# A three-layer decoder kernel on one core: the order of steps between batches, and the loads and splits of the opening

## The chip, the cores and the metric

The kernel runs on one core of one Trainium2 chip, as one launch. The metric is the device time of that core in microseconds (us), all four batches and all three layers.

## The reference, cut to what matters

Three layers over x of shape (4, 1024, 512), in float32:

```python
# layer 1, self attention, 16 heads of 32
aperture, expression = sigmoid(x @ Wa + ba), sigmoid(x @ We + be)
p = softmax((x @ Wi) heads @ (x @ Wo) heads.T / sqrt(32))
a = p * aperture[query] * expression[key]; a = a / (a.sum(-1) + 1e-8)
c = a @ (x @ Wv) heads, each head rotated and scaled by constants of its own
x1 = layernorm(x + c @ Wout)
# layer 2, cross attention with a mask: queries from x1, keys and values from ctx
x2 = layernorm(x1 + softmax(mask(q @ k.T / sqrt(32))) @ v @ Wo + bo)
# layer 3, sixteen gated heads of 64, causal
out = layernorm(x2 + experts(x2))
```

The softmax subtracts each query's largest score, so every score tile is computed twice: once for its maximum, once for the exponential.

## The kernel before, in words

One function (L298) builds the two attention layers as lists of steps, and every engine walks the same list (L549 SyncE, L696 GpSimd, L847 TensorE, L1006 ScalarE, L1269 VectorE) and does its part of each step, waiting on semaphores whose counts come from the list. The order of the list is thus the order on every engine, and it is written out by hand in `pair_steps` (L50) and `section_steps` (L121). There are five sections: the opening (L304: None, then layer 0), a loop over three batches of layer 1, the last batch of layer 1 going over to layer 2, a loop over three batches of layer 2, and its last. Layer 1 is called unmasked here (att 0) and layer 2 masked (att 1). The third layer follows as a function of its own and is not touched.

A batch has eight pairs of heads. Pair p takes 8 key blocks kt. In a block TensorE computes four score units `st` (L931; masked ones add the mask by a second matmul, L934), ScalarE takes the exponential of each (L1133), and one block later TensorE multiplies the result with V and with ones or gates (`pv`, L873). Between them stand `sm` units, two matmuls of 512 columns (L890) whose row maxima VectorE takes (L1369, masked L1365), for a later pair: `MAXIMA` (L38) says how many in each block. When a pair's sixteen maxima are there, `mneg` transposes them (L898), ScalarE copies them (L1076) and issues a DMA of the row into the pair's stacked operand (L1080), and the pair's first `st` waits for it (L926). Steps due in a block are held in `due` and put behind the second two score units of the next (L80, L89, L91). `stack` steps (L577) are six DMAs of SyncE that bring one pair's rows of Q and K into that operand.

Between two batches stand: V's eight units (L947), context tiles `ct` split into two parts by ScalarE and GpSimd (L1057, L811), eight `out` units (L976), K's and Q's eight units each (L936), transposes `xt` of the finished rows (L988), the first pair's sixteen maxima, its row and its stack. Every unit is 12 matmuls (`parts`, L827), as each float32 operand is split into a rounded part and a rest, three products for each of four tiles. Units of the kinds in L35 take turns in two PSUM banks, and those in L36 in two wider ones. Splits are made by GpSimd (L682) or, where `fast` (L310) says so, by ScalarE (L1015) and VectorE (L1307). Inputs and weights pass through a staging buffer of two slots (L383, L553 to L576). The last pair's normalization is seven `norm` steps on VectorE in masked sections (L1383), one each behind V's units (L155, L156). Key masks (8 to 15) are made from int32 by VectorE (L1320) out of two staging slots; `mload` n waits for mask n - 2 (L621). In masked sections they stand behind V's units (L166), in the section that goes over to layer 2 at the places of `mask_places` (L112). `vsum` (L787) adds V's rows on GpSimd under K's units; `CS` (L970) takes their mean. The gates `EX` (L956) run through exponential, sum and a reciprocal on 32 x 512 (L1350) for each half, then `AP` transposes them (L962).

In the opening (L148 to L151) SyncE first issues eleven small constant loads (L535 to L546), for which TensorE, GpSimd, ScalarE and VectorE wait, then input and V's weights chunk by chunk through the two slots; GpSimd splits the input; K's weights are loaded behind V's units (L169) and split by GpSimd (L187 to L189). TensorE waits for all chunks of both before `EX` and V (L958, L950).

```python
for n in range(1 if att == 0 else 7):
    tail[n + 1].append(("norm", PAIRS - 1, n))
...
steps += with_maxima(fill, (3, 3, 3, 3, 2, 2))
assert not first
steps += [("mneg", 0), ("stack", 1)] + last
```

## Time and profile before

| | us |
|---|---|
| median of 3 runs | 4500.99 |
| lowest, highest | 4493.58, 4504.22 |
| the profiled execution, its time | 4493.35 |
| its span, first to last instruction | 4491.5 |

The mean granted TensorE clock over the span is 0.964 of full. All durations in the prediction come from that one execution. A row of a timeline has the start in us from the span's start, the length in us, the engine, line, operation, names of output and inputs, shape and count, and in brackets how long the engine had been idle before it and who ended that. Rows merge instructions of one kind that follow each other; a name with q (POOLq, DVEq) is an engine's sequencer, whose drain or semaphore released the wait. Lengths of matmuls are modelled, so starts are the better measure.

### The profile page before, as it was taken

The page shows a single profiled execution, that of the slowest core. Times are in us where ns is not written, and L with a number is a line of the kernel's source. Part 1 is how long each engine was busy: PE and PEld are TensorE (multiplying, and loading weights), DVE is VectorE, ACT ScalarE, POOL GpSimd, SP SyncE. Part 2 cuts the span into 40 slices and gives each one's busy share as a digit, 9 for nine tenths or more (in the row PEclk, how much of TensorE's full clock was granted, in tenths as well). Part 3 has the DMA queues.
Part 4 walks back from the last instruction along what each step waited for, and adds up shares of the span by engine and source line. Part 5 has one row for each costly group of instructions (what it writes and reads, how often), then busy time and mean ns, then how long its engine had stood idle before and what let it go on. Part 6 is the DMA issues. An engine that isn't in the chain of part 4 may idle for free. (4 is left out here: it accounts for less than half of the span.)

```text
span 4491.5 us, 65447 instructions
## 1 busy us (share of the span) xinstructions
PE 4094.5 (91%) x20596; PEld 2374.2 (53%) x20596; DVE 2557.7 (57%) x4092; ACT 1704.6 (38%) x3114; POOL 1800.2 (40%) x1263
## 2 busy tenths in 40 slices
PE   4899989989999999899989988998998599999998
PEld 3543744364446436443644364436443477777776
DVE  2564456446534655576567566756674555565554
ACT  1355145425443553344234424442444322222222
POOL 2223122222241224476357535754664244444343
PEclk8999999999998999999999999999999799999998
DMA  2321232132213224322422333223220300000000
GB/s 82 73 50 48 71 93 59 53 85 65 56 51 94 52 62 150 85 43 72 141 67 43 90 127 76 53 94 119 57 43 20 139 27 27 27 29 30 29 29 12
DMA packets 136375, 294.68 MB, mean 66 GB/s; under 512 B 19856, under 2 KB 37904, under 8 KB 136016
## 3 DMA queue, kind: packets, MB, share of 16 engines
q1 hardware_dynamic: 125520, 272.93, 22.5%
q10 hardware_dynamic: 10496, 17.31, 1.1%
q8 instruction: 183, 3.00, 0.3%
q14 instruction: 176, 1.44, 0.1%
HBM read 145.74 MB, written 43.25 MB: 42 GB/s over the span
## 5 line engine op out<-in xcount | busy, mean ns | idle before, releaser
L1133 ACT ACTIVATE probs_a<-half_a 128x512 f32<-128x512 f32 x2048 | 1120.8, 595 | 976.7 <-PE half_a L934 451.0
L931 PE MATMUL half_a<-stack_a 97*128 97x512 f32 x2048 | 874.0, 485 | 75.1 <-DMA stack_a<-mrow_a 36.5
L1369 DVE TENSOR_REDUCE mx_a<-wide_a 128x1 f32<-128x1024 f32 x512 | 601.3, 1219 | 548.3 <-PE wide_a L890 542.3
L1365 DVE CUSTOM_DVE_ANT_0 wide_a<-wide_a,mask_q_a 128x1024 f32<-128x1024 f32 x512 | 619.5, 1245 | 289.3 <-PE wide_a L890 278.4
L890 PE MATMUL wide_a<-stack_a 96*128 96x512 f32 x2048 | 674.3, 438 | 61.3 <-DVE mx_a L1369 31.0
L931 PEld LDWEIGHTS half_a<-stack_a 97*128 97x128 f32 x2048 | 377.3, 194 | 633.1 <-ACT probs_a L1133 326.3
L779 POOL TENSOR_TENSOR psums_a<-psums_a,probs_a 128x1024 f32<-128x1024 f32 x232 | 559.7, 2432 | 144.2 <-ACT probs_a L1133 121.3
L1758 PE MATMUL work_e<-w_in_e,x_e 128*128 128x512 f32 x2304 | 573.9, 401 | 17.7 <-DVEq L2014 10.3
L873 PE MATMUL acc_a<-probs_a,v_a 128*32 128x512 f32 x4096 | 553.0, 610 | 3.1 <-ACT u_a L1104 3.0
L890 PEld LDWEIGHTS wide_a<-stack_a 96*128 96x128 f32 x2048 | 386.0, 196 | 230.7 <-DVE mx_a L1369 57.0
L1758 PEld LDWEIGHTS work_e<-w_in_e,x_e 128*128 128x128 f32 x2304 | 429.7, 191 | 119.4 <-issue 20.3
L934 PE MATMUL half_a<-mask_k_a,eye_a 128*128 128x512 fp8e5 x1024 | 406.0, 397 | 0.0
L1726 POOL TENSOR_TENSOR weighted_e<-weighted_e 128x512 f32<-128x512 f32 (+2 forms) x288 | 242.0, 840 | 187.4 <-DVEq L2041 148.5
L873 PE MATMUL acc_a<-probs_a,e_one_a 128*2 128x512 f32 x2048 | 271.5, 597 | 0.0
L934 PEld LDWEIGHTS half_a<-mask_k_a,eye_a 128*128 128x128 fp8e5 x1024 | 100.5, 98 | 229.2 <-issue 198.1
L831 PE MATMUL half_a<-w_a,ct_a 128*128 128x512 f32 x768 | 191.8, 410 | 27.6 <-POOLq L812 25.4
L831 PE MATMUL half_a<-stack_a,wkv_a 128*128 128x512 f32 x768 | 187.5, 402 | 16.9 <-POOLq L720 9.3
L743 POOL MEMSET stack_a<- 1x2048 f32 x16 | 28.8, 1800 | 432.1 <-PE half_a L831 431.1
L2036 DVE TENSOR_TENSOR weighted_e<-work_e,rw_e 128x512 f32<-128x512 f32 x192 | 132.7, 691 | 109.2 <-PE work_e L1758 63.9
L1758 PE MATMUL work_e<-w_out_e,mixed_t_e 128*128 128x512 f32 x768 | 187.4, 400 | 3.6 <-DVEq L2086 3.6
L831 PE MATMUL half_a<-wkv_a,stack_a 128*128 128x512 f32 x768 | 184.9, 400 | 4.7 <-DVE v_a L1330 3.8
L831 PE MATMUL half_a<-stack_a,w_a 128*128 128x512 f32 x768 | 183.4, 392 | 4.5 <-DVEq L1288 3.0
(238 smaller groups left out, 4558.9 us busy)
## 6 DMA issues: line engine op xcount, KB each, us to landing
stack_a<-qk_a SPq DMA_DIRECT2D x336, 256.0 KB, 4.9
y_a<-x SPq DMA_DIRECT2D x8, 2048.0 KB, 8.8
x<-y_a SPq DMA_DIRECT2D x8, 2048.0 KB, 7.5
mstage_a<-mask SPq DMA_DIRECT2D x32, 512.0 KB, 4.3
mstage_a<-mask_t SPq DMA_DIRECT2D x32, 512.0 KB, 4.1
stage_a<-x_t SPq DMA_DIRECT2D x24, 512.0 KB, 3.7
stack_a<-first_a SPq DMA_DIRECT2D x48, 256.0 KB, 5.0
x_t<-xts_late_a ACTq DMA_DIRECT2D x10, 1024.0 KB, 7.6
```

The lines of the kernel that those rows point to most:

```text
L779: op = lambda h: pool.tensor_tensor(psums[:, h, :], psums[:, h, :], probs[:, kt % 2 * 2 + h, :], ALU.add)
L831: last = pe.matmul(out, a(k), b(k), start=(k == 0 and n == 0), stop=(k == KT - 1 and n == 2))
L873: last = pe.matmul(out, left, right[:, c * CH:(c + 1) * CH], start=opens or ((kt == 0) and not (masked and part)), stop=closes or ((kt == ...
L890: last = pe.matmul(bank[:, c * CH:(c + 1) * CH], stack[0:3 * DH, SLOT[p], h, t * P:(t + 1) * P], stack[0:3 * DH, SLOT[p], 2 + h, c * CH:(c ...
L931: last = pe.matmul(bank[:, :], stack[0:3 * DH + 1, s, 2 + h, kt * P:(kt + 1) * P], stack[0:3 * DH + 1, s, h, c * CH:(c + 1) * CH], start=T ...
L934: last = pe.matmul(bank[:, :], eye8[:, :], mask_k[:, kt, c * CH:(c + 1) * CH], start=False, stop=True)
L1133: act.activation(probs[:, kt % 2 * 2 + h, c * CH:(c + 1) * CH], bank[:, :], ACT.Exp, scale=SCALE).then_inc(free, 1)
L1365: dve.tensor_tensor_reduce(bank[:, :], bank[:, :], mask_q[:, t, :], 1.0, -3e38, ALU.add, ALU.max, mx[:, p % 3, n:n + 1]).then_inc(free, 1)
L1369: dve.tensor_reduce(mx[:, p % 3, n:n + 1], bank[:, :], AX.X, ALU.max).then_inc(free, 1)
L1726: pool.tensor_tensor(buf[:, 0:n], buf[:, 0:n], buf[:, n:2 * n], ALU.add)
L1758: last = pe.matmul(out, a(k), b(k), start=(k == 0 and n == 0), stop=(k == tiles - 1 and n == 2))
L2036: dve.tensor_tensor(prod.rearrange("p (e d) -> p e d", d=HD), bank[:, :].rearrange("p (e d) -> p e d", d=HD), rw[:, t, (w % 2) * 8:(w % 2) ...
```

## The change

It does six things. (1) `MAXIMA`: pair 0 takes no maxima in its first block, two in its second and three in its seventh; pair 4 takes three in its last two. (2) A due `mneg` goes behind the first two score units of its block; in pair 5 it goes to the end of the block in which it falls due. (3) `with_maxima` cuts a unit in two halves (`part`) with one maximum between them and the others ahead; Q's, K's and the transposes' order changes with it, and V's mean and two transposes stand ahead of the row in masked boundaries. (4) The last pair's `norm` steps stand two to a V unit. (5) In masked sections all eight key masks move from V's units to K's first four, two each. (6) The opening: the input's four chunks are loaded ahead of the constants into places of their own, V's and K's weights behind them; all are split by ScalarE and VectorE in place; V's weights lie where Q's do later and are split behind the gates, K's behind V's second and third unit; Q's weights are loaded at once. The reciprocal of the gates is taken once, after the transposes, on 128 x 256.

```diff
-MAXIMA = ((2, 3, 3, 3, 3, 3, 2, 2),) + ((2,) * 8,) * 4 + ((2, 3, 3, 3, 3, 3, 1, 0), (2, 2, 2, 2, 1, 0, 0, 0), (0,) * 8)
+MAXIMA = ((0, 2, 3, 3, 3, 3, 3, 2),) + ((2,) * 8,) * 3 + ((2, 2, 2, 2, 2, 2, 3, 3),) + ((2, 3, 3, 3, 3, 3, 1, 0), (2, 2, 2, 2, 1, 0, 0, 0), (0,) * 8)
...
-            steps += [("st", p, kt, 0, c) for c in range(NC_)]
-            misc = due
+            steps += [("st", p, kt, 0, c) for c in range(NC_)] + due
             rate = MAXIMA[p][kt]
             units_ = [ahead.pop(0) for n in range(rate)]
             due = [("mneg", m[1]) for m in units_ if m[2:] == (1, TT - 1)]
...
-                steps += [units_[0], ("st", p, kt, 1, 0), units_[1], ("st", p, kt, 1, 1)] + misc
+                steps += [units_[0], ("st", p, kt, 1, 0), units_[1], ("st", p, kt, 1, 1)]
             else:
-                steps += units_ + [("st", p, kt, 1, c) for c in range(NC_)] + misc
+                steps += units_ + [("st", p, kt, 1, c) for c in range(NC_)]
...
             steps += [("pv", *before, part) for part in parts] + late
+            if p == 5:
+                steps += due
+                due = []
...
+def mask_places(att):
+
+    if att == 1:
+        return {("K", n // 2): (TT + n, 2) for n in range(0, TT, 2)}
+    place = {("V", 3 + n): (4 + n, 1) for n in range(5)}
+    place.update({("out", 1 + 2 * n): (9 + n, 1) for n in range(4)})
+    place.update({("K", n): (13 + n, 1) for n in range(3)})
...
+        if nxt != 1 or (kind, n) not in mask_at:
+            return []
+        from_, count = mask_at[kind, n]
+        return [step for m in range(from_, from_ + count)
+                for step in [("mask", m)] + ([("mload", m + 2)] if m + 2 < 2 * TT else [])]
...
         for unit, rate in zip(units, rates):
-            out.extend(unit)
-            out.extend(first[:rate])
-            del first[:rate]
+            out += first[:rate - 1]
+            del first[:rate - 1]
+            out.append(("part", *unit))
+            out.append(first.pop(0))
+            out.append(unit)
         return out
...
-        steps += [("load", "xk", 0), ("load", "wv", 0), ("split", "xk", 0), ("split", "wv", 0)]
-        steps += [("load", "xk", 1), ("load", "wv", 1), ("split", "xk", 1), ("split", "wv", 1)]
-        steps += [("load", "xk", 2), ("load", "xk", 3), ("split", "xk", 2), ("split", "xk", 3)]
-        steps += [("turn_in",), ("EX", 0), ("EX", 1)]
+        steps += [("load", "wq", 0), ("load", "wq", 1), ("turn_in",)]
+        steps += [("split", "xk", k) for k in range(KT)] + [("EX", 0), ("EX", 1), ("split", "wv", 0), ("split", "wv", 1)]
...
         for n in range(1 if att == 0 else 7):
-            tail[n + 1].append(("norm", PAIRS - 1, n))
+            tail[(n + 1) // 2 + (1 if att == 0 else 0)].append(("norm", PAIRS - 1, n))
...
-            if att == 1:
-                steps += [("mask", TT + t)] + ([("mload", TT + t + 2)] if t < TT - 2 else [])
             steps += masks("V", t) + tail[t]
-        steps += [("load", "wk", 0), ("load", "wk", 1)]
+            if att is None and t in (1, 2):
+                steps.append(("split", "wk", t - 1))
+        if att is not None:
+            steps += [("load", "wk", 0), ("load", "wk", 1)]
...
-    elif nxt is not None:
-        for k in range(2):
-            steps += [("split", "wk", k), ("load", "wq", k)]
...
-            steps += [("Q", 0, 0), ("Q", 1, 0), ("Q", 0, 1), ("stack", 0)] + xt[:HALF] + [("Q", 1, 1)]
-            fill = [[("Q", 2, 0)], [("Q", 2, 1)], [("Q", 3, 0)], [("Q", 3, 1)], xt[HALF:HALF + 2], xt[HALF + 2:]]
-            last = [("CS", n) for n in range(4)]
+            steps += [("Q", 0, 0)] + xt[:2] + [("Q", 0, 1), ("stack", 0), ("Q", 1, 0), ("Q", 1, 1)] + xt[2:HALF]
+            steps += with_maxima([("Q", g, c) for g in (2, 3) for c in range(NC_)], (4, 3, 3, 3))
+            steps += first + [("CS", n) for n in range(4)] + xt[HALF:HALF + 2]
+            steps += [("mneg", 0), ("stack", 1)] + xt[HALF + 2:]
         else:
-            ks = [[(kind, g, c)] for kind, g in (("K", 0), ("K", 1), ("Q", 0), ("Q", 1)) for c in range(NC_)]
+            ks = [[(kind, g, c)] for kind, g in (("K", 0), ("K", 1), ("Q", 0)) for c in range(NC_)]
             for n, step in enumerate(more):
                 ks[n].append(step)
             ks[len(more) - 1] += store
             ks[5].append(("stack", 0))
             for step in ks:
                 steps += step
-            fill = [[("K", 2, 0)], [("K", 2, 1), ("Q", 2, 0)], [("Q", 2, 1), ("K", 3, 0)], [("K", 3, 1), ("Q", 3, 0)],
-                    [("Q", 3, 1)], xt[:2]]
-            last = xt[2:]
-        steps += with_maxima(fill, (3, 3, 3, 3, 2, 2))
-        assert not first
-        steps += [("mneg", 0), ("stack", 1)] + last
+            steps += [("K", 2, 0), ("K", 2, 1), ("K", 3, 0)]
+            fill = [("K", 3, 1)] + [("Q", g, c) for g in (1, 2, 3) for c in range(NC_)]
+            steps += with_maxima(fill, (3, 3, 2, 2, 2, 2, 2))
+            steps += first + xt[:HALF] + [("mneg", 0), ("stack", 1)] + xt[HALF:]
         steps += [("ones",), ("group", 1), ("stack", 2), ("load", "wo", 0), ("load", "wo", 1)]
         steps += [("split", "wo", 0), ("split", "wo", 1)]
...
-    fast = lambda plan, what: what == "wq" or (plan.att is None and what == "wv")
+    direct = lambda plan, what: plan.att is None and what in ("xk", "wv", "wk")
+    fast = lambda plan, what: what == "wq" or direct(plan, what)
...
+        raws = {"xk": sb("xk_raw", [P, KT, S], at=place["stack"] + 2 * 16 * S),
+                "wv": sb("wv_raw", [P, 2, S], at=place["w0"] + 8 * S),
+                "wk": sb("wk_raw", [P, 2, S], at=place["first"] + 8 * S)}
...
-            w = wkv[sec.nxt] if what in ("wv", "wk") else w0
+            w = wkv[sec.nxt] if what == "wk" or (what == "wv" and sec.att is not None) else w0
...
+            for k in range(KT):
+                sp.dma_start(raws["xk"][:, k, :], own["kv_src"][0:1, k * P:(k + 1) * P, :].rearrange("b p s -> (b p) s"))\
+                  .then_inc(direct_in["xk"][k], 16)
...
+            for what in ("wv", "wk"):
+                for k in range(2):
+                    sp.dma_start(raws[what][:, k, :].rearrange("p (k n) -> p k n", k=2),
+                                 own[what][2 * k * P:(2 * k + 2) * P, :].rearrange("(k p) n -> p k n", p=P))\
+                      .then_inc(direct_in[what][k], 16)
...
+                    begun = kind != "part" and ("part", *step) in sec.steps
+                    tiles = range(KT)
+                    if kind == "part":
+                        step = step[1:]
+                        kind = step[0]
+                        tiles = range(KT // 2)
+                    elif begun:
+                        tiles = range(KT // 2, KT)
...
-                    if not half_ring.opens(sec, step):
+                    if not begun and not half_ring.opens(sec, step):
                         pe.wait_ge(half_free[b], n)
...
+                        w = wkv[sec.nxt] if sec.att is not None else w0
...
-                        if k == 0 and what == "wq" and sec.att is not None:
-                            half_unit(act, sec, ("out", TT - 1))
+                        if k == 0 and what == "wq":
+                            half_unit(act, sec, ("V" if sec.att is None else "out", TT - 1))
...
                         dve.tensor_scalar(over, z, 1.0, 1e-8, ALU.add, ALU.mult)
                         dve.drain().then_inc(over_ready, 1)
                         dve.tensor_scalar(z, z, 1.0, None, ALU.add)
-                        dve.drain()
-                        dve.reciprocal(z, z)
                         dve.drain().then_inc(gate_ready, 1)
                     elif kind == "AP":
                         bank, free = half_unit(dve, sec, step)
                         dve.tensor_copy(gate[:, :, :], bank[:, 0:TT * 2 * H].rearrange("p (t h) -> p t h", t=TT))\
                            .then_inc(free, 1)
+                        dve.drain()
+                        dve.reciprocal(gate[:, :, :], gate[:, :, :])
                         dve.drain()
```

## Rows read from the trace of the kernel before

**Rows 1.** The page: busy time by engine, and one costly group.
```profile
PE 4094.5 (91%) x20596; PEld 2374.2 (53%) x20596; DVE 2557.7 (57%) x4092; ACT 1704.6 (38%) x3114; POOL 1800.2 (40%) x1263
...
L1133 ACT ACTIVATE probs_a<-half_a 128x512 f32<-128x512 f32 x2048 | 1120.8, 595 | 976.7 <-PE half_a L934 451.0
```

**Rows 2.** Waits of TensorE: who for whom, us in total, times, longest.
```profile
PE half_a L931 <- DMA stack_a<-mrow_a: 36.5, 12, 4.7
...
PE wide_a L898 <- DVE mx_a L1365: 19.3, 16, 1.4
```

**Rows 3.** Timeline of the opening: start, us, engine, line, names; idle before, releaser.
```profile
9.93 0.33 POOL L684 TENSOR_SCALAR wsm_a<-wsm_raw_a 128x128 fp32r<-128x128 f32 x1 [7.39 <-DMA bo_a<-L_xattn_bo]
...
18.62 1.22 DVE L1307 TENSOR_TENSOR wkv_a<-stage_a,wkv_a 128x1024 fp32r<-128x1024 f32 x1 [8.15 <-ACT wkv_a L1015]
...
37.16 8.46 PE L831 MATMUL half_a<-stack_a,wsm_a 128*32 128x512 f32 x24 [37.16 <-POOLq L720]
...
51.39 3.34 DVE L1350 RECIPROCAL gate_t_a<-gate_t_a 32x512 f32<-32x512 f32 x1
...
55.83 21.39 PE L831 MATMUL half_a<-wkv_a,stack_a 128*128 128x512 f32 x84
...
92.91 13.47 PE L831 MATMUL half_a<-stack_a,wkv_a 128*128 128x512 f32 x48 [9.28 <-POOLq L720]
...
106.21 11.04 PE L831 MATMUL half_a<-stack_a,w_a 128*128 128x512 f32 x48
...
154.48 0.59 PE L898 MATMUL wide_a<-neg_eye_a,mx_a 128*16 128x128 f32 x2 [1.46 <-DVEq L1195]
...
158.97 1.22 PE L931 MATMUL half_a<-stack_a 97*128 97x512 f32 x2 [3.90 <-DMA stack_a<-mrow_a]
```

**Rows 4.** DMA issues by line: count, KB each, median us to landing.
```profile
y_a<-x SPq DMA_DIRECT2D x8, 2048.0 KB, 8.8
...
mstage_a<-mask_t SPq DMA_DIRECT2D x32, 512.0 KB, 4.1
...
stack_a<-mrow_a ACTq DMA_DIRECT2D x64, 8.0 KB, 1.8
```

**Rows 5.** Timeline of TensorE, boundary between the first two unmasked batches.
```profile
531.34 2.08 PE L890 MATMUL wide_a<-stack_a 96*128 96x512 f32 x4 [2.75 <-DMA stack_a<-qk_a]
...
559.82 0.73 PE L890 MATMUL wide_a<-stack_a 96*128 96x512 f32 x2 [0.85 <-DVE mx_a L1369]
...
568.51 0.39 PE L898 MATMUL wide_a<-neg_eye_a,mx_a 128*16 128x128 f32 x2 [1.57 <-DVEq L1195]
...
580.52 1.21 PE L931 MATMUL half_a<-stack_a 97*128 97x512 f32 x2 [3.45 <-issue]
```

**Rows 6.** Timeline of TensorE, pair 5's end in the first unmasked batch.
```profile
381.89 0.28 PE L898 MATMUL wide_a<-neg_eye_a,mx_a 128*16 128x128 f32 x1
...
385.41 0.73 PE L931 MATMUL half_a<-stack_a 97*128 97x512 f32 x2 [2.27 <-DMA stack_a<-mrow_a]
```

**Rows 7.** Timeline of TensorE, boundary between the first two masked batches.
```profile
2174.51 16.58 PE L831 MATMUL half_a<-w_a,ct_a 128*128 128x512 f32 x60 [4.33 <-POOLq L812]
...
2202.06 3.03 PE L831 MATMUL half_a<-stack_a,wkv_a 128*128 128x512 f32 x12 [1.79 <-DVE y_a L1429]
...
2224.58 5.62 PE L831 MATMUL half_a<-stack_a,w_a 128*128 128x512 f32 x24
...
2278.43 0.79 PE L931 MATMUL half_a<-stack_a 97*128 97x512 f32 x1 [4.70 <-DMA stack_a<-mrow_a]
```

**Rows 8.** Windows: us, busy time of PE PEld DVE ACT POOL, granted clock, DMA.
```profile
2174.00:2180.00 6.00, 5.49 (x13) 4.40 (x14) 0.87 (x1) 0.00 (x0) 4.49 (x5) 0.51 0.11 40
```

**Rows 9.** Timelines of VectorE and TensorE: masks in K's and V's units.
```profile
1776.15 1.47 DVE L1320 TENSOR_SCALAR mask_k_a<-mstage_a 128x1024 fp8e5<-128x1024 int32 x1 [0.23 <-issue]
...
1785.24 5.73 PE L831 MATMUL half_a<-stack_a,wkv_a 128*128 128x512 f32 x24 [1.48 <-DVE first_a L1281]
...
2151.36 0.68 DVE L1320 TENSOR_SCALAR mask_k_a<-mstage_a 128x1024 fp8e5<-128x1024 int32 x1
```

28 lines of the change are left out of this document (12 added, 16 removed).

## The prediction

> **What bounds the kernel now.** I read the page first, then the waits by engine, the timeline of each kind of boundary between batches, the DMA issues, and short stretches for the clock. TensorE is busy for 91% of the span [rows 1], and every other engine has room, so a change pays only where TensorE stands still or runs at the lower clock. The waits of TensorE show that this is a handful of places, repeated by batch: the row of negated maxima that must land before a pair's scores (36.5 us in 12 waits, [rows 2]), splits, maxima taken in threes. The timelines show the places. Eight sections of pairs (four without mask, four masked) stand with seven boundaries between them: three between unmasked batches, one from unmasked to masked, three between masked ones. A projection unit of 12 matmuls takes 11.04 / 4 = 2.76 us at full clock [rows 3].
>
> **The opening.** Today TensorE's first unit starts at 37.16, V at 55.83, K at 92.91 after 9.28 of waiting for GpSimd's split of K's weights, and the first scores at 158.97 [rows 3]. The change issues four input loads ahead of eleven constants, and nearly every engine waits for all constants. They are in at about 9.9 today [rows 3]. A 2 MB load takes 8.8 us [rows 4], which is the whole input; I put the constants at 12, between 10 (the load costs them nothing) and 14. Then ScalarE rounds four chunks and VectorE subtracts, 1.22 each plus some 0.1 of drain [rows 3]: 12 + 1.3 for the first table + 1.1 + 4 x 1.33 gives 19.7, so the gate projection starts at 20 and, taking 8.46 as now, ends at 28.5. Its bias, exponential and sums take some 2.5 (from 45.6 to 55.83 today, less two reciprocals of 3.34 and a transpose of 1), and V's weights, now split behind it, two more steps of 1.33 and a copy: V starts at 34, that is 22 earlier. V ran from 55.83 to 83.63 (92.91 less 9.28); eight units are 22.1 and I leave 2.4 for the derived weights that VectorE makes meanwhile. K's weights are split under V's first units, two subtractions of 1.22 on a VectorE that has one copy per unit, so K starts at 58.5: 34.4 earlier. The splits' cover is V; without it they cost 2.5. From K to the first scores are 66.1 today. Sixteen units are 44.2, sixteen maxima 16 x 0.45 = 7.3, the row's trip 4.5 [rows 3], with 1.5 for small changes of operand 57.5: 8.6 less, 2.4 of it K's first units at the low clock. **Opening: -43**, bounds -35 and -48.
>
> **The reciprocal.** Two of 3.34 on 32x512 [rows 3] per batch become one on 128x256, half the elements in a row, so about 1.7. In the opening the two are on the path and are counted above. At the three later places they stand beside pair 7's matmuls and only the last few tenths reach TensorE: **-1.5** for three, bounds 0 and -3. The new one stands before V's first copy, and two banks cover it; uncovered it costs 1.7.
>
> **Boundaries between unmasked batches.** In the maxima phase TensorE does three in a row and waits 0.85 to 1.0 for VectorE each time, then 1.57 before the row [rows 5]. Cutting a projection into halves with a maximum between puts 1.4 us of matmuls where the wait is, against 1.2 per maximum of VectorE. That removes about 4.5 and 1.7, and 0.3 of low clock: 6.5 x 3 = **-19.5**, bounds -10 and -25. The wait for the stacked pair at 531.34 (2.75) stays, since three units lie between its issue and use before and after. So does the 3.45 before 580.52, which is the loop's turn and not the row.
>
> **The row of pair 6.** Today the transposed maxima come at 381.89, behind pair 5's last scores, and the next scores start at 385.41 after 2.27 of waiting [rows 6]. The change issues them at the end of the block before, four score units (some 2.2 us) earlier. Their row then lands during the last block. I take 2.0 for each unmasked section, 1.5 for each masked one (its maxima end later on VectorE), and 4 in all for the low clock that follows some of these waits: **-18**, bounds -10 and -24.
>
> **The other rows.** They move ahead of the block's maxima. The maximum after next then needs the bank that ScalarE frees behind two exponentials (595 ns each, [rows 1]) and a copy: about 0.7 us of new waiting. In masked pairs it replaces a wait of 1.2 for VectorE (19.3 in 16 times, [rows 2]), but the maxima beside it give part back: net -0.2 each. In unmasked ones it replaces nothing, 20 times, net +0.4, as part of the block's own wait for exponentials goes. **+5**, bounds -10 and +20. Shifting two maxima from pair 0 to pair 4 makes three-unit blocks where two-unit ones stood, but empties a block that ScalarE limits: **+2**, bounds -4 and +8.
>
> **Masked boundaries, what they win.** The last pair's normalization is finished three V units sooner, so the output projection no longer waits 4.33 for context tiles [rows 7]. GpSimd's bias additions keep about 0.5. The wait also put TensorE at the lower level: the granted clock is 0.51 in 2174 to 2180 [rows 8], and 60 matmuls took 16.58 where full clock gives 13.8. That is 4.0 + 2.8 = 6.8, three times: **-20.4**, bounds -12 and -23. The reordered Q units, the halves and the means ahead of the row shorten the 53.9 from 2224.58 to 2278.43 [rows 7]. I take four stalls of about 1.2 down to one, and 2 less in front of the row, but 2 more for V's mean and Q's copies: -4.4 in two boundaries, 0 in the third (which had the smallest stalls) and -2.1 in the first one to masks: **-11**, bounds 0 and -20.
>
> **Masked boundaries, what they lose.** All eight key masks move from V's units to K's first four. Only two stages exist: a load waits for the mask two before it, lands 4.1 later [rows 4], and the mask takes 0.7 to 1.5 [rows 9]. Four rounds, three loads apart at 4.9 us, are some 15 us from the first mask, which comes 5.4 after K starts at 2202.06. VectorE executes in order, so behind the last pair of masks stand the layer norm and the low part of K's fifth unit, whose bank the seventh needs: free at 23 after K's start instead of 17. Behind them, on SyncE's queue, stand the two cut-in loads of the next input, 512 KB each as the masks, so Q starts at 29.7 to 31.7 rather than 22.5 after K. A trace of this exists: in the first boundary three masks stood in K's units, and K waited 1.48 for VectorE [rows 9]. **9.2 x 3 = +27.6** with the low clock, bounds 0 (loads land in time) and +42.
>
> One row shows more: a mask takes 0.68 beside V but 1.47 beside GpSimd's additions of V's rows [rows 9]. By the Trainium skill (SBUF — State Buffer, Who interferes with whom), the port pair that VectorE and GpSimd share is an exclusive lock: a tensor_scalar from and to SBUF waits until GpSimd's running instruction is over. By that rule the trace agrees, and six masks blocked by a whole addition each would add about 5 us more to the chain; with plain durations the sum stays as above.
>
> **Sum.** -43 - 1.5 - 19.5 - 18 + 5 + 2 - 20.4 - 11 + 27.6 = -79. The profiled execution took 4493.35 with a span of 4491.5, which gives 4414.5. The median shown, 4500.99, is 7.6 above it and the profiled one is at the low end of the runs; I forecast 4419 for the median.
>
> **Rivals.** (1) The masks' chain is hidden: loads land within 3.6 and the masks never hold the fifth unit. The 0.68 rows speak for it, the 1.48 of waiting with only three masks against it. Without the 27.6 the time is 4391. (2) The chain and the new bank waits are dearer: 14 per masked boundary (+14.4 more) and 0.4 more in each of 36 rows (+14) give 4448. For it speaks that VectorE and GpSimd collide exactly there. (3) The opening is held by the constants: 2 MB ahead of them, landing at 14 or later, with V's weights behind them, wins 35 instead of 43: 4427. (4) Slower: the row comes one block too late. Maxima of pairs 1 to 5 now end one block later, so their row has about 4.4 us until the next pair's first scores. Its trip is two exponentials, a copy, an issue and 1.8 to landing [rows 4], 3.4. If the trip passed 6.4, each of 40 pairs would wait 2 us, +80, and the change would be lost; beyond that it is slower, at a trip of 6.8 some 4510. The boundary's 3.90 behind stacked loads [rows 3] shows that trips can grow, but within pairs no load of a stack is in flight then. (5) The change does not do what it says for the reciprocal: outside the opening it was hidden, worth 0, 4421; this moves the forecast little.
>
> **How the numbers follow.** Forecast 0.58 with rivals 3 and 5 inside it, rival 1 0.20, rival 2 0.19, rival 4 0.03. The range goes to 4390 and 4452: it holds the middles of rivals 1 and 2 and leaves out their outer halves and rival 4, some 0.2. Faster by more than 0.2% (9 us, about what a measurement of this kernel can tell from no change) 0.96, within it 0.01, slower 0.03, since only rival 4 reaches that side.
>
> **What would show it.** In the changed profile: first gate matmul near 20, V near 34, K near 58, first scores near 116; no three-in-a-row waits for maxima; no row wait at pair 6; the output projection of masked boundaries starting within 1 us of V's end; and K's seventh unit there waiting some 6 us for VectorE, with Q late by 7 to 9. If that last wait is missing, rival 1 holds; if the pairs are longer than now, rival 2 or 4. The forecast is wrong if the first scores come after 125 or the masked boundaries get longer by over 5 us.

## The result, and the profile after

| | before | after |
|---|---|---|
| median of 17 runs each, us | 4497.4 | 4488.4 |
| lowest, highest | 4489.4, 4505.0 | 4478.4, 4494.6 |
| the profiled execution, its time | 4493.35 | 4494.6 |
| its span | 4491.5 | 4492.8 |

The ratio is 0.9977, interval 0.9970 to 0.9984: the change wins 9 us, of 79 forecast. The profiled execution of the changed kernel is the longest of its 17 and comes out 1.3 longer than the profiled one before, so what the traces say of both kernels holds in its parts, but adds up to some 10 us too little.

The working measure is the time between exponentials of ScalarE. A section runs from the start of a batch's first exponential to the end of its last, a boundary from there to the next first. One row stands for each kernel, and comes from the 2048 exponentials of its one profiled execution.

| kernel | opening | 3 unmasked boundaries | into masks | 3 masked boundaries | 4 unmasked sections | 4 masked sections |
|---|---|---|---|---|---|---|
| before | 161.4 | 383.0 | 131.5 | 401.0 | 1169.2 | 1205.6 |
| after | 120.2 | 373.0 | 133.6 | 433.8 | 1176.7 | 1217.9 |
| forecast for after | 118 | 362 | 129 | 399 | 1168 | 1196 |

So the opening did what was forecast; every other column came out 4 to 35 us longer than forecast. (The forecast row is the row before with the terms of the sum put into their columns.)

**Opening.** TensorE's timeline (start, length, engine, line, names, count, idle before and who ended it), with the first row of GpSimd:

```profile
14.91 0.33 POOL L700 TENSOR_SCALAR wsm_a<-wsm_raw_a 128x128 fp32r<-128x128 f32 x1 [12.37 <-DMA bo_a<-L_xattn_bo]
...
23.22 6.90 PE L847 MATMUL half_a<-stack_a,wsm_a 128*32 128x512 f32 x24 [23.22 <-DVEq L1335]
...
35.85 21.06 PE L847 MATMUL half_a<-w_a,stack_a 128*128 128x512 f32 x84 [1.88 <-issue]
...
61.47 11.04 PE L847 MATMUL half_a<-stack_a,wkv_a 128*128 128x512 f32 x48
...
117.68 0.94 PE L955 MATMUL half_a<-stack_a 97*128 97x512 f32 x2 [4.25 <-DMA stack_a<-mrow_a]
```

The constants are in at 14.9, past the forecast's bound of 14, but the gates start at 23.2, V at 35.9 and K at 61.5; the first scores at 117.7 are 41.3 earlier than in [rows 3].

**Masked boundary.** The same view, the first boundary between masked batches, to be laid beside [rows 7] and [rows 9]:

```profile
2160.87 3.02 PE L847 MATMUL half_a<-stack_a,wkv_a 128*128 128x512 f32 x12 [1.78 <-DVE y_a L1456]
...
2165.72 10.34 POOL L813 TENSOR_TENSOR vsum_a<-vsum_a,v_a 128x512 f32<-128x512 f32 x6
2166.63 2.63 DVE L1347 TENSOR_SCALAR mask_k_a<-mstage_a 128x1024 fp8e5<-128x1024 int32 x2 [0.32 <-issue]
...
2179.66 0.69 DVE L1347 TENSOR_SCALAR mask_k_a<-mstage_a 128x1024 fp8e5<-128x1024 int32 x1 [1.52 <-DMA mstage_a<-mask_t]
...
2185.68 0.69 DVE L1347 TENSOR_SCALAR mask_k_a<-mstage_a 128x1024 fp8e5<-128x1024 int32 x1 [2.58 <-DMA mstage_a<-mask_t]
2186.29 0.74 DVE L1307 SCALAR_TENSOR_TENSOR first_a<-half_a,bk_a,first_a 128x512 fp32r<-128x512 f32 x1
...
2187.09 7.08 PE L847 MATMUL half_a<-stack_a,wkv_a 128*128 128x512 f32 x24 [9.03 <-DVE first_a L1307]
...
2195.51 3.03 PE L847 MATMUL half_a<-stack_a,w_a 128*128 128x512 f32 x12 [1.35 <-DVEq L1325]
```

The chain forecast is there: VectorE waits 2.58 for the last load, makes the last mask, then K's fifth low part, and TensorE has waited 9.03. Q starts 34.6 after K, not 31; before it was 22.5 [rows 7]. The output projection starts 24.0 after V instead of 26.8, but new waits of 0.38 and 1.09 for VectorE's sums stand inside it, and K starts 27.2 after it where it was 27.5.

**Unmasked boundary.** Behind the maxima's phase, which did get shorter:

```profile
526.62 0.39 PE L914 MATMUL wide_a<-neg_eye_a,mx_a 128*16 128x128 f32 x2
...
527.74 0.47 ACTq L1179 DMA_DIRECT2D x_t<-xts_early_a  x1
528.50 0.27 ACT L1102 ACTIVATE mrow_a<-wide_a 16x128 fp32r<-16x128 f32 x1 [1.17 <-issue]
529.01 0.87 ACTq L1106 DMA_DIRECT2D stack_a<-mrow_a  x1
...
533.24 0.40 ACTq L1179 DMA_DIRECT2D x_t<-xts_early_a  x1
...
539.57 1.22 PE L955 MATMUL half_a<-stack_a 97*128 97x512 f32 x2 [6.67 <-issue]
...
541.04 1.28 ACT L1159 ACT_TABLE_LOAD   x1 [8.14 <-PE half_a L955]
```

The fourth transpose now ends just ahead of the row, and with it ScalarE issues the 1 MB store of the transposed half (527.74) before the row (529.01). The DMA view of this stretch says what that does:

```profile
x_t<-xts_early_a ACTq DMA_DIRECT2D x2, 1024.0 KB, 7.8
stack_a<-qk_a SPq DMA_DIRECT2D x6, 256.0 KB, 5.3
stack_a<-mrow_a ACTq DMA_DIRECT2D x1, 8.0 KB, 6.8
```

The 8 KB row took 6.8 us to land, against 3.7 in the same boundary before. From the transposed maxima to the first exponential are 15.6 us, before 15.9: what was won in the phase of maxima stands, but nothing more. The late row is not what TensorE waited for last here, though: it was in at 535.8, and TensorE's first scores come 3.8 later, after 6.67 that the profile calls issue, the turn of the loop (3.45 before). In the second boundary the row was in 2.3 us ahead of the scores (5.23 of issue, 3.55 before). Only in the third, where no loop turns, did TensorE wait for the row, which landed 6.9 after its issue instead of 4.3.

**Pairs.** The waits of TensorE, to be laid beside [rows 2]:

```profile
PE half_a L955 <- ACT probs_a L1159: 48.4, 70, 6.7
PE half_a L847 <- DVE first_a L1307: 28.5, 4, 9.1
...
PE half_a L955 <- DMA stack_a<-mrow_a: 15.8, 8, 4.3
...
PE wide_a L914 <- DVE mm_a L1235: 10.7, 8, 2.5
PE wide_a L906 <- DMA stack_a<-qk_a: 10.6, 3, 3.8
PE half_a L1000 <- DVE vmean_a L1402: 10.4, 4, 2.6
```

The waits for the row fell from 36.5 to 15.8. In their place stand others: for exponentials (48.4 us, 27.4 before; the longest, 6.7, at the start of a section), for VectorE ahead of the transposed maxima (10.7, most of it in pair 5), and for V's mean (10.4). In pair 5 of the first masked section, where the wait for the row is gone, TensorE's timeline has instead:

```profile
2031.67 0.39 PE L914 MATMUL wide_a<-neg_eye_a,mm_a 128*16 128x128 f32 x2 [2.40 <-DVE mm_a L1235]
```

### The profile page after: what moved, and what is told of

Same layout as the page of the kernel before. It is cut to its first block and busy times, and to the rows that moved or that the text cites. A ratio compares the mean times of both kernels' runs of the same rounds, so it can differ in the third digit from the quotient of the medians.

```text
span 4492.8 us, 65435 instructions
## 1 busy us (share of the span) xinstructions
PE 4115.9 (92%) x20596; PEld 2370.4 (53%) x20596; DVE 2571.8 (57%) x4094; ACT 1714.3 (38%) x3120; POOL 1774.8 (40%) x1251
## 3 DMA queue, kind: packets, MB, share of 16 engines
q1 hardware_dynamic: 125520, 272.93, 22.5%
## 5 line engine op out<-in xcount | busy, mean ns | idle before, releaser
L955 PE MATMUL half_a<-stack_a 97*128 97x512 f32 x2048 | 873.3, 485 | 79.6 <-ACT probs_a L1159 48.4
L847 PE MATMUL half_a<-stack_a,w_a 128*128 128x512 f32 x768 | 204.2, 411 | 3.2 <-DVEq L1325 2.2
L847 PEld LDWEIGHTS half_a<-stack_a,wkv_a 128*128 128x128 f32 x768 | 150.7, 197 | 71.6 <-DVE first_a L1307 30.2
```

The lines of the kernel that those rows point to most:

```text
L847: last = pe.matmul(out, a(k), b(k), start=(k == 0 and n == 0), stop=(k == KT - 1 and n == 2))
L955: last = pe.matmul(bank[:, :], stack[0:3 * DH + 1, s, 2 + h, kt * P:(kt + 1) * P], stack[0:3 * DH + 1, s, h, c * CH:(c + 1) * CH], start=T ...
```

## The experiments

Each was run beside the kernel before on the same chip. D is its median less that kernel's (which moved between 4495.6 and 4501.8 from one sitting to the next); the changed kernel's own D is -9.0. In the table the columns are those above.

| kernel | median | D | opening | 3 unm. b. | into masks | 3 masked b. | unm. sections | masked sections |
|---|---|---|---|---|---|---|---|---|
| 1 masks beside V | 4446.9 | -49.7 | 120.4 | 371.3 | 133.6 | 392.8 | 1175.2 | 1215.8 |
| 2 old counts of maxima | 4472.8 | -23.8 | 120.4 | 374.6 | 131.4 | 431.5 | 1164.1 | 1213.3 |
| 3 old order in pairs | 4473.3 | -23.3 | 120.4 | 371.9 | 129.0 | 427.9 | 1170.3 | 1213.3 |
| 4 opening alone | 4476.6 | -20.0 | 127.0 | 384.8 | 131.9 | 406.0 | 1169.8 | 1211.5 |
| 5 = 1, old norms | 4462.5 | -39.4 | 120.9 | 373.5 | 132.0 | 406.8 | 1176.3 | 1213.6 |
| 6 = 1, old masked phase | 4460.0 | -41.8 | 119.2 | 373.9 | 133.7 | 400.7 | 1178.9 | 1214.7 |
| 7 = 1 and 3 | 4437.8 | -64.1 | 120.4 | 374.0 | 129.2 | 394.1 | 1165.0 | 1215.3 |
| 8 = 7, transposes moved | 4414.1 | -87.7 | 120.0 | 350.6 | 125.4 | 388.7 | 1173.4 | 1214.6 |
| 9 half the masks | 4469.2 | -26.4 | 121.6 | 373.1 | 131.8 | 412.8 | 1177.0 | 1216.9 |
| 10 = 8, no store behind the row | 4409.4 | -86.2 | 120.6 | 348.7 | 125.2 | 385.3 | 1172.1 | 1214.3 |
| 11 = 8, old reciprocal | 4412.8 | -82.8 | 127.4 | 350.6 | 127.3 | 388.1 | 1170.2 | 1207.1 |
| 12 = 8, early row unmasked | 4394.5 | -101.1 | 120.1 | 350.5 | 127.0 | 387.6 | 1155.2 | 1213.3 |
| 13 = 10 and 12 | 4396.8 | -103.1 | 120.0 | 347.8 | 126.7 | 388.5 | 1157.8 | 1214.9 |
| 14 = 1 and 2 | 4438.6 | -61.2 | 121.5 | 373.3 | 133.3 | 395.3 | 1166.7 | 1213.5 |
| 15 = 12, whole units | 4446.4 | -53.4 | 127.7 | 362.9 | 131.4 | 413.3 | 1156.7 | 1216.0 |

Intervals of the ratios are 0.0013 to 0.002 wide on each side, 6 to 9 us, so a difference of two D's is known to some 7 to 12 us only. Smaller effects below rest on the columns, and on waits seen in the traces.

### 1. The masks beside V again

```diff
     if att == 1:
-        return {("K", n // 2): (TT + n, 2) for n in range(0, TT, 2)}
+        return {("V", n): (TT + n, 1) for n in range(TT)}
```

> The changed kernel with its key masks one behind each of V's units again, in masked boundaries alone; the two norms per unit, the cut units and all else stay. Theory A (the masks' chain of loads in K's units is the cost): the wait of K's seventh unit, 9.2 and 8.8 us, is gone, Q starts some 22 to 24 us after K instead of 34.6, and each of the three masked boundaries gets shorter by 9 to 12 us, 27 to 36 in all: about 4457. Rival B (the chain only changes place, since masks and norms now share VectorE beside V and the output projection waits for context tiles again): the boundaries get shorter by under 5 us each, 4475 or more. Both: the 10.4 to 13.8 us from the maxima's transpose to the first exponential stay as they are.

The masked boundaries lost 41.0 us, the kernel 40.7. K's eight units run through in TensorE's timeline:

```profile
2158.72 23.67 PE L847 MATMUL half_a<-stack_a,wkv_a 128*128 128x512 f32 x96 [1.79 <-DVE y_a L1456]
2182.23 2.94 PE L847 MATMUL half_a<-stack_a,w_a 128*128 128x512 f32 x12
```

Theory A holds, and the cost is above its upper end: 41 where the forecast took 27.6. Q came 10.5 to 12.0 earlier after K in each boundary, 33.6 in all. The rest stands behind Q: a phase of maxima shorter by 1.5, 2.9 and 2.9 and, in the second boundary, 3.4 less from the transposed maxima to the first exponential, ScalarE's late turn of the loop (below).

### 2. The numbers of maxima as before

```diff
-MAXIMA = ((0, 2, 3, 3, 3, 3, 3, 2),) + ((2,) * 8,) * 3 + ((2, 2, 2, 2, 2, 2, 3, 3),) + ((2, 3, 3, 3, 3, 3, 1, 0), (2, 2, 2, 2, 1, 0, 0, 0), (0,) * 8)
+MAXIMA = ((2, 3, 3, 3, 3, 3, 2, 2),) + ((2,) * 8,) * 4 + ((2, 3, 3, 3, 3, 3, 1, 0), (2, 2, 2, 2, 1, 0, 0, 0), (0,) * 8)
```

> The changed kernel with the numbers of maxima per block as before (pair 0: 2,3,3,3,3,3,2,2; pair 4: two in every block), all else as changed. Theory A (the two maxima moved to pair 4 cost 1.3 to 1.4 us there in each of eight sections, against at most 1 won in pair 0): pair 4 gets shorter by 1.4 each, pair 0 longer by 0 to 0.9, and the kernel is 5 to 11 us faster than the changed one, about 4480. Rival B (pair 4's 1.4 us come from the earlier row of maxima, and not from the two maxima): pair 4 stays at 37.3, the time within 3 us of the changed kernel's.

15 us by D. Theory A, past its upper end. Pair 4 went from 37.3 to 36.2 in unmasked sections and from 38.3 to 36.9 in masked ones: the third units of maxima cost 1.1 to 1.4 us in each of eight sections, 10 together. In the unmasked sections pairs 1 to 3 got 3.8 shorter in sum and pair 0, which has its full first block again, 2.0 (37.7 to 38.5, against 38.1 to 38.9), so there the block that was emptied gave nothing. In two masked sections pair 0 grew by 2.7 and 2.6; a small instruction of VectorE took 2.1 us in it, as in experiment 4.

### 3. The order inside the pairs as before

```diff
-            steps += [("st", p, kt, 0, c) for c in range(NC_)] + due
+            steps += [("st", p, kt, 0, c) for c in range(NC_)]
+            misc = due
...
-                steps += units_ + [("st", p, kt, 1, c) for c in range(NC_)]
+                steps += units_ + [("st", p, kt, 1, c) for c in range(NC_)] + misc
...
-            if p == 5:
-                steps += due
-                due = []
```

with experiment 2's edit.

> The changed kernel with the whole order inside the pairs as before: the maxima's numbers, the row's place behind the second two score units, and pair 5 without its early row. Boundaries and opening as changed. Theory A (the row placed early costs 0.4 us in every pair without mask and, in pair 5, trades 3 us of waiting for the row against 3 us of waiting for VectorE): all eight sections get shorter, by 20 us together, about 4469. Rival B (the sections are longer because of what the boundary leaves behind for their first pair, so their inner order does not matter): pairs 1 to 5 keep their lengths within 0.3 us and the time stays within 5 us of the changed kernel's.

14 us by D, the same as experiment 2 alone; the sections are 11.0 shorter, where theory A had 20. Pairs 1 to 4 are back at their old lengths in the unmasked sections, but pair 6's row waits again. No worth can be told here of the row's new place and the early row of pair 6, taken together; most of what the pairs lost is the numbers of maxima.

### 4. The opening alone

The changed kernel with experiments 1 and 3, the old norms (experiment 5), the old order of masked boundaries (6) and of unmasked ones:

```diff
-            fill = [("K", 3, 1)] + [("Q", g, c) for g in (1, 2, 3) for c in range(NC_)]
-            steps += with_maxima(fill, (3, 3, 2, 2, 2, 2, 2))
-            steps += first + xt[:HALF] + [("mneg", 0), ("stack", 1)] + xt[HALF:]
+            fill = [[("K", 2, 0)], [("K", 2, 1), ("Q", 2, 0)], [("Q", 2, 1), ("K", 3, 0)], [("K", 3, 1), ("Q", 3, 0)],
+                    [("Q", 3, 1)], xt[:2]]
+            steps += after_units(fill, (3, 3, 3, 3, 2, 2))
+            steps += [("mneg", 0), ("stack", 1)] + xt[2:]
```

> The kernel before with the opening and the single reciprocal alone: pairs, maxima between projections, norms, masks and their order in every boundary as before. Theory A (the opening's gain is real and kept): the first exponential comes at 129, 32 us earlier (the 41 of the changed kernel less some 8 to 9 that the cut units bring there), all later sections and boundaries within 1 us of before: 4463 to 4467. Rival B (part of the opening's gain is lost later, to the clock or to later loads): the sections behind it are longer by 5 us or more in sum, 4470 or more.

The first exponential comes 34.4 us earlier, the kernel gains 20. By D, the other five changes together thus cost some 11 us. Rival B by its numbers: sections and boundaries behind the opening, unchanged in their steps, are 14 longer. The timeline of GpSimd and VectorE shows one way in which that happens. In the first masked section, pair 0, before:

```profile
1873.41 0.18 DVE L1209 TENSOR_SCALAR mm_a<-mx_a 128x16 f32<-128x16 f32 x1
1873.51 2.37 POOL L779 TENSOR_TENSOR psums_a<-psums_a,probs_a 128x1024 f32<-128x1024 f32 x1 [0.41 <-issue]
```

and the same two instructions here:

```profile
1841.87 4.68 POOL L801 TENSOR_TENSOR psums_a<-psums_a,probs_a 128x1024 f32<-128x1024 f32 x2 [0.41 <-issue]
1842.13 2.15 DVE L1241 TENSOR_SCALAR mm_a<-mx_a 128x16 f32<-128x16 f32 x1 [0.45 <-issue]
...
1845.52 0.74 PE L912 MATMUL wide_a<-stack_a 96*128 96x512 f32 x2 [1.77 <-DVE mx_a L1398]
```

A subtraction on 128x16 takes 0.18 when it starts 0.10 ahead of GpSimd's addition, and 2.15, until the first of the two additions of that row is over, when it starts 0.26 behind it. TensorE then waits 1.77 for the maximum behind. Pair 0 is 1.3, 2.6 and 2.1 longer in three masked sections, each with this row: 6 of the 14. In the last boundary, 3.4 longer, another small instruction of VectorE went from 0.2 to 2.1 in the same way. Why the order of the two engines flipped was not settled; VectorE's idle time of 0.45 "issue" ahead of the instruction is not there in the row of before. The numbers of maxima in pair 0 bear on it: this subtraction takes under 0.3 in all 20 masked sections of the five kernels with the new numbers, and over 2.1 in one to four of the four sections of each of the twelve with the old ones. The other 5 us were not traced.

### 5. The last norms as before

```diff
-            tail[(n + 1) // 2 + (1 if att == 0 else 0)].append(("norm", PAIRS - 1, n))
+            tail[n + 1].append(("norm", PAIRS - 1, n))
```

on experiment 1.

> The changed kernel with the masks behind V's units (as in the first experiment, 4446.9) and the last pair's norms one per V unit again, as before. Theory A (the earlier norms win what was forecast, 6.8 us per masked boundary, and the first experiment keeps it): with them undone the output projection waits over 4 us for its context tiles again, each masked boundary gets longer by 5 to 7 us, and the kernel comes to 4462 to 4468. Rival B (in the first experiment the wait had only moved, to VectorE's sums behind the output units, 0.8, 1.2 and 1.95 us, and the masks that share VectorE): the boundaries get longer by under 3 us each, 4447 to 4456.

10.3 us by D, between the two; the three masked boundaries grew by 14.0, the one into masks shrank by 1.6. The wait for context tiles is back:

```profile
2134.61 16.58 PE L847 MATMUL half_a<-w_a,ct_a 128*128 128x512 f32 x60 [4.35 <-POOLq L828]
```

From V's first unit to the output projection's are 26.8 again, 24.6 to 26.2 in experiment 1, 26.4 to 26.8 before the change. From V's to K's are 2.2 or 2.3 more in each boundary, 6.7 in all; the rest of the 14 stands behind K. So the term is 7 to 14 and not 20.4: masks and norms share VectorE (in experiment 1 TensorE waits 1.8 for it among V's units), and VectorE's sums behind the output units took over part of the wait.

### 6. Masked boundaries with the old order and no cut units

```diff
-            steps += [("Q", 0, 0)] + xt[:2] + [("Q", 0, 1), ("stack", 0), ("Q", 1, 0), ("Q", 1, 1)] + xt[2:HALF]
-            steps += with_maxima([("Q", g, c) for g in (2, 3) for c in range(NC_)], (4, 3, 3, 3))
-            steps += first + [("CS", n) for n in range(4)] + xt[HALF:HALF + 2]
-            steps += [("mneg", 0), ("stack", 1)] + xt[HALF + 2:]
+            steps += [("Q", 0, 0), ("Q", 1, 0), ("Q", 0, 1), ("stack", 0)] + xt[:HALF] + [("Q", 1, 1)]
+            fill = [[("Q", 2, 0)], [("Q", 2, 1)], [("Q", 3, 0)], [("Q", 3, 1)], xt[HALF:HALF + 2], xt[HALF + 2:]]
+            steps += after_units(fill, (3, 3, 3, 3, 2, 2))
+            steps += [("mneg", 0), ("stack", 1)] + [("CS", n) for n in range(4)]
```

on experiment 1.

> The changed kernel with the masks behind V's units and, in the four boundaries that lead into a masked batch, Q's units, transposes, maxima and means in the order of before, with no unit cut in two. Theory A (the new order wins nothing there: the maxima's phase is no shorter, 26.9 against 28.4 us, V's mean costs 2.79 us of waiting, the second Q transposes 3.31, and ScalarE, whose last transposes now stand behind the row, starts its turn of the loop late and holds the first exponentials 4.5 us): time within 4 us of the first experiment's 4446.9, and the wait of 4.5 us for the first exponential gone. Rival B (the forecast's mechanism, stalls of maxima filled by half units, holds and is worth 3 us or more per boundary): 4455 or more.

7.9 us both by D and in the three boundaries: theory A falls, the new order is worth what the forecast said (11, less what it put on the boundary into masks, which gained nothing). It might have been more: the waits of experiment 1 for V's mean (2.63) and for Q's first low part (3.15, where 0.97 and 1.24 stood before) are paid out of it, and 3.87 for the first exponentials stands behind it.

### 7. Experiments 1 and 3 together

> The first experiment (masks behind V's units) and the third (order inside the pairs as before) together. Theory A (the two costs are independent: the first took 41 us off the changed kernel, the third 15): 4430 to 4437, the sections of pairs together 8 to 16 us shorter than in the first experiment. Rival B (they overlap: what the pairs' order costs appears only behind a late boundary): 4443 or more.

-64.1: experiment 1's 40.7 and experiment 3's 14.3 add up to the 55.1 measured. Theory A but for 0.8 us, with no sign of an overlap that D could tell.

### 8. The transposes moved

```diff
-            steps += [("K", 2, 0), ("K", 2, 1), ("K", 3, 0)]
-            fill = [("K", 3, 1)] + [("Q", g, c) for g in (1, 2, 3) for c in range(NC_)]
-            steps += with_maxima(fill, (3, 3, 2, 2, 2, 2, 2))
-            steps += first + xt[:HALF] + [("mneg", 0), ("stack", 1)] + xt[HALF:]
+            steps += [("K", 2, 0), ("K", 2, 1), ("K", 3, 0), ("K", 3, 1)] + xt[:HALF]
+            fill = [("Q", g, c) for g in (1, 2, 3) for c in range(NC_)]
+            steps += with_maxima(fill, (3, 3, 3, 3, 2, 2))
+            steps += first + xt[HALF:-1] + [("mneg", 0), ("stack", 1)] + xt[-1:]
```

and, in the boundaries into masked batches,

```diff
-            steps += [("Q", 0, 0)] + xt[:2] + [("Q", 0, 1), ("stack", 0), ("Q", 1, 0), ("Q", 1, 1)] + xt[2:HALF]
+            steps += [("Q", 0, 0), ("Q", 0, 1), ("stack", 0), ("Q", 1, 0)] + xt[:2] + [("Q", 1, 1)] + xt[2:HALF]
...
-            steps += first + [("CS", n) for n in range(4)] + xt[HALF:HALF + 2]
-            steps += [("mneg", 0), ("stack", 1)] + xt[HALF + 2:]
+            steps += first + xt[HALF:-1] + [("mneg", 0), ("stack", 1)] + xt[-1:] + [("CS", n) for n in range(4)]
```

on experiment 7.

> The experiment before this one, with the transposes of the finished rows moved: in unmasked boundaries K's last units come first, then four transposes, then Q's cut units with maxima, three transposes, the row, one transpose; in the boundaries that lead into a masked batch three more transposes stand ahead of the row, one behind it, V's mean behind that. So the 1 MB store of a transposed half is no longer issued just ahead of the row on ScalarE's queue, and ScalarE has less to do ahead of its turn of the loop. Theory A (the row landed 6.8 to 7.0 us after its issue only because that store was ahead of it, and the first scores then waited for the row and for the loop's turn): the row lands after some 3.7 to 4.5 us, the time from the maxima's transpose to the first exponential falls from 15.6 to about 10 us in unmasked boundaries and each gets shorter by 3 to 7 us; masked ones by 1 to 4; 10 to 28 us together, 4405 to 4425. Rival B (ScalarE's turn of the loop, 5.5 us or more from its last instruction, sets the start whatever the row does): under 2 us per boundary, 4425 or more.

Theory A in sum (23.6 by D): the three unmasked boundaries lost 23.4 us (7.8 each, above its upper end), the one into masks 3.8, the three masked ones 5.4 together; pairs 5 and 6 of the unmasked sections gave 10 back. But less than half of the 23.4 lies behind the row, where theory A had all of it. From the transposed maxima to the first exponential the boundaries lost 3.1, 2.6 and 4.7; only in the third did the row's landing decide in experiment 7, and there 7.0 after its issue became 3.5. The other 13.0 lie ahead of the row, although three more transposes stand there. TensorE's timeline shows what went, experiment 7 first:

```profile
490.95 2.07 PE L904 MATMUL wide_a<-stack_a 96*128 96x512 f32 x4 [3.57 <-DMA stack_a<-qk_a]
```

```profile
491.85 1.16 PE L903 MATMUL wide_a<-stack_a 96*128 96x512 f32 x4
```

The first maxima waited for the stacked pair, 3.57, 3.44 and 3.29 us in the three boundaries, and the clock was low behind it. With a unit of K and four transposes ahead of them no wait is left, and the granted clock stays full, by the windows

```profile
490.90:499.00 8.10, 8.05 (x22) 6.39 (x23) 3.76 (x4) 0.60 (x1) 0.00 (x0) 0.60 0.27 57
```

```profile
489.20:497.00 7.80, 7.35 (x39) 5.83 (x38) 3.77 (x4) 3.37 (x6) 0.00 (x0) 1.00 0.54 131
```

(stretch, us, busy time and number of instructions of TensorE, its loads, VectorE, ScalarE and GpSimd, granted clock, DMA share, GB/s). Behind the row, the row lands 5.0 after its issue and the scores are made at once, at 524.1, but TensorE then waits 5.3 for ScalarE, whose own timeline is:

```profile
519.07 0.53 ACTq L1103 DMA_DIRECT2D stack_a<-mrow_a  x1
519.65 0.60 ACT L1169 ACTIVATE xts_early_a<-half_a 128x512 f32<-128x512 f32 x1 [0.84 <-PE half_a L1011]
520.58 0.40 ACTq L1176 DMA_DIRECT2D x_t<-xts_early_a  x1
530.35 1.28 ACT L1156 ACT_TABLE_LOAD   x1 [10.11 <-issue]
```

9.4 us from its last instruction of one turn of the loop to its first of the next, with nothing that the profile shows to wait for. The boundary that leaves the loop has no such gap (7.1 us from the transposed maxima to the exponential, against 13.7).

### 9. Half of the masks in K's units

```diff
-        return {("K", n // 2): (TT + n, 2) for n in range(0, TT, 2)}
+        place = {("V", HALF + n): (TT + n, 1) for n in range(HALF)}
+        place.update({("K", n): (TT + HALF + 2 * n, 2) for n in range(2)})
+        return place
```

on the changed kernel.

> The changed kernel with half of the moved masks: key masks 8 to 11 one each behind V's fifth to eighth unit, 12 to 15 two each behind K's first two units, in masked boundaries; all else as changed. Theory A (a chain of loads through two slots: each further pair of masks costs a round of load and mask, about 5 us, as VectorE waits for it in order): two rounds fewer, so K's seventh unit waits under 2 us instead of 9, and at least three quarters of the 41 us of the first experiment are won: 4446 to 4458. Rival B (VectorE is held by the masks' own work, in proportion to their number): half is won, 4463 to 4473, and K's seventh unit waits some 4 to 5 us.

17.4 us by D, 43% of the 40.7: the time is rival B's. The wait is neither's: K's seventh unit still waits

```profile
2180.57 7.35 PE L849 MATMUL half_a<-stack_a,wkv_a 128*128 128x512 f32 x24 [2.57 <-DVE first_a L1309]
```

and Q starts 26.9 after K, against 34.6 with eight masks and 23.5 with none. So at that place the first four masks cost 3.4 and the next four 7.7, which is the chain; but a shorter wait is still followed by a phase of maxima of 28.2, 29.6 and 29.7 us, as in the changed kernel, where experiment 1 has 26.7 to 26.8. The time thus does not fall in step with the wait.

### 10. No store behind the row

```diff
-            steps += with_maxima(fill, (3, 3, 3, 3, 2, 2))
-            steps += first + xt[HALF:-1] + [("mneg", 0), ("stack", 1)] + xt[-1:]
+            steps += with_maxima(fill[:5], (3, 3, 3, 3, 2)) + xt[HALF:] + with_maxima(fill[5:], (2,))
+            steps += first + [("mneg", 0), ("stack", 1)]
```

on experiment 8.

> The kernel of the experiment with moved transposes (4414), and in unmasked boundaries the second half's four transposes ahead of Q's last cut unit, so that nothing stands behind the row of maxima and no 1 MB store is issued behind it. Theory A (ScalarE's turn of the loop takes 5.5 us when few transfers are in flight and 8 to 9.4 when a 1 MB store is among them, and runs from its last instruction): its idle time ahead of the first exponential's table falls from 9.4 to 5.5 or 6.5 us, the time from the maxima's transpose to the first exponential from 13.6 to 8 to 10 us, and the two unmasked boundaries inside the loop get shorter by 2 to 4 us each, the one outside it by 0 to 2: 4405 to 4411. Rival B (the turn's length does not depend on the store): those boundaries change by under 1.5 us, 4411 or more.

The boundaries inside the loop changed by -1.7 and -1.1, the one outside by +0.9; D is the same within its interval. ScalarE's gap is 8.1 and 8.8 us instead of 9.4 and 9.5. Theory A, which had 2 to 4 us for each of the two, falls: the store has at most a small part in it.

### 11. The reciprocal as before

```diff
                         dve.tensor_scalar(z, z, 1.0, None, ALU.add)
+                        dve.drain()
+                        dve.reciprocal(z, z)
                         dve.drain().then_inc(gate_ready, 1)
...
-                        dve.drain()
-                        dve.reciprocal(gate[:, :, :], gate[:, :, :])
```

on experiment 8.

> The kernel of the experiment with moved transposes (4414), with the gates' reciprocal taken twice on 32 x 512 ahead of the transposes again, as before the change, instead of once on 128 x 256 behind them. Theory A (it is on the path of the opening alone): the opening gets longer by 2 to 6 us, the three unmasked boundaries by under 0.7 each: 4417 to 4421. Rival B (VectorE's work ahead of V's first copies is on the path in the later boundaries too): they get longer by over 1 us each, 4422 or more.

The opening grew by 7.4, above theory A's range (V starts at 42.1 instead of 35.6: two reciprocals of 3.34 on the path against one of 1.75), the three unmasked boundaries by 0.0. By D it is 4.9, as 7.5 us came off the masked sections. In three of them GpSimd and VectorE fell the other way again, the subtraction taking 0.17 and not 2.1, and pair 0 took 41.3 to 41.8 instead of 43.5 to 44.6.

### 12. The early row of pair 6, unmasked sections only

```diff
+            if p == 5 and not masked:
+                steps += due
+                due = []
```

on experiment 8 (which holds experiment 3's order).

> The kernel of the experiment with moved transposes (4414), and in unmasked sections alone the row of pair 6 issued at the end of its block of pair 5, as in the change; masked sections keep the old place. Theory A (it removes the row's wait of 2.3 us there and loses 0.5 to 1 to the maxima): each of the four unmasked sections is shorter by 0.5 to 2.5 us, 3 to 8 us together: 4406 to 4411. Rival B (the wait is only replaced by one for VectorE, as in the masked sections, where 3 us went and 3 us came): no section changes by over 0.5 us, 4413 or more.

The four unmasked sections lost 18.2 us, the kernel 13.4 by D: theory A, and more than it gave. Pairs 5 and 6 together take 297.0 us in the four sections, 315.7 in experiment 8 and 305.3 in experiment 7, which has the same order inside the pairs. So 8.3, 2.1 a section, are the row's wait; that is the forecast's size. The rest is time that experiment 8 lost in these pairs against 7.

### 13. Experiments 10 and 12 together

> The two experiments on top of the moved transposes together: pair 6's row early in unmasked sections (4394.5) and the second half's transposes ahead of Q's last cut unit in unmasked boundaries. Theory A (independent): another 1 to 4 us shorter than 4394.5, by the two boundaries inside the loop: 4389 to 4394. Rival B (the shorter boundary is lost again, as ScalarE's turn of the loop was still 8.1 and 8.8 us without the store): 4393 or more.

The same as experiment 12 within the interval (-103.1, -101.1). Rival B's number, theory A's boundaries (2.7 shorter).

### 14. The row's place alone

Experiments 1 and 2 together; beside experiment 7 it differs by the row's place and pair 5.

> The changed kernel with the masks behind V's units and the numbers of maxima as before; what stays of the change inside the pairs is the row's place, behind the first two score units, and pair 5's row at its block's end. It differs from the kernel with masks and pairs as before (4437.8) by that alone. Theory A (the row's place costs 0.2 us in each of four unmasked pairs and wins pair 6's row in unmasked sections, 2 to 4 us each there; in masked ones 3 us of waiting for the row become 3 us of waiting for VectorE): 4428 to 4437. Rival B (the early place costs more than pair 6's row wins): 4440 or more.

-61.2 against -64.1, no difference that can be told. Pairs 1 to 4 are 0.2 longer in unmasked sections; in masked ones the row's wait in pair 5 is paid to VectorE instead.

### 15. Whole units

```diff
-            steps += with_maxima(fill, (3, 3, 3, 3, 2, 2))
+            steps += after_units([[f] for f in fill], (3, 3, 3, 3, 2, 2))
```

and the same for the Q units of masked boundaries, on experiment 12.

> The kernel of the fastest experiment (4394.5) with no unit cut in two: the maxima stand in threes and twos behind whole units, as before the change, the rest of the order kept. Theory A (the forecast's term: a wait of 0.85 to 1.2 us for VectorE at each third maximum comes back, four times per boundary): the time from the first maximum to the transpose of the maxima grows from 26.2 to 30 us or so in unmasked boundaries and from 24.4 to 28 in masked ones, 20 to 30 us for the opening and seven boundaries: 4414 to 4425. Rival B (the cut units win little, as the masked phase, 28.4 us before and after the change, suggests): 4395 to 4405.

47.7 us by D, twice theory A. The stalls are back in TensorE's timeline:

```profile
501.23 1.09 PE L914 MATMUL wide_a<-stack_a 96*128 96x512 f32 x4
503.18 0.73 PE L914 MATMUL wide_a<-stack_a 96*128 96x512 f32 x2 [0.85 <-DVE mx_a L1404]
503.75 2.90 PE L855 MATMUL half_a<-stack_a,w_a 128*128 128x512 f32 x12
506.48 1.09 PE L914 MATMUL wide_a<-stack_a 96*128 96x512 f32 x4
508.43 0.73 PE L914 MATMUL wide_a<-stack_a 96*128 96x512 f32 x2 [0.85 <-DVE mx_a L1404]
```

Opening +7.6, unmasked boundaries +4.1 each, masked ones +8.6 each. The number is not the cut's alone: with the cut two of the maxima, in masked boundaries three, also stand ahead of the first unit, and without it none.

## Why the prediction was wrong, point by point

The sum was -79 and -9 was measured. By its own terms:

| term | forecast | measured | by |
|---|---|---|---|
| opening, reciprocal in it | -43 | -41.2 | profile after |
| reciprocal, later places | -1.5 | 0 | 11 |
| unmasked boundaries | -19.5 | -10 | profile after |
| row of pair 6 | -18 | -2, of it unmasked -6, masked +4 | pairs 5 and 6 of after |
| other rows | +5 | +3 | 14 |
| numbers of maxima | +2 | +15 | 2 |
| earlier norms | -20.4 | -7 to -14 | 5 |
| Q's order, halves, means | -11 | -8 | 6 |
| mask chain | +27.6 | +41 | 1 |

The measured column adds up to between -9 and -16, against the -9 measured: the terms were taken from different kernels and single executions, and the turns of GpSimd against VectorE (experiments 4 and 11, up to 9 and 7.5 us) lie between them, so the sum says no more than that no large term is missing.

**Opening: right in size**, though the constants came at 14.9 and not at 12, past their bound, and the gates 3.2 late with them. From the gates to V it then took 12.6 against 14, and from K to the first scores 56.2 against 57.5. The condition of rival 3 (constants at 14 or later) was met, but not its price: 41.3 were won and not 35. By experiment 4 the kernel keeps only 20 us of such a gain.

**Mask chain: right in mechanism, mis-sized.** The range for this term, 0 to 42, held it. What was taken too short is the round: the durations came from places where less ran beside them. The chain took 19.7 from the first mask to the end of the last, against some 15; its loads landed after 3.6 to 5.0 us and not 4.1. Among GpSimd's additions stand three masks, 2.63 for two and 1.04, and two subtractions of Q's weights between the masks took 2.31 and 2.32 where one takes 1.22 in the opening. (The 5 us that the forecast named for six masks blocked by additions were 1.6, for three.) The wait of 9.0 (6 forecast) is followed by lower clock: the granted clock in the maxima's phase was 0.89 after and 0.96 in experiment 1, by the windows

```profile
2211.90:2240.30 28.40, 23.59 (x122) 17.93 (x122) 22.94 (x39) 3.44 (x6) 7.19 (x5) 0.89 0.47 111
```

```profile
2199.77:2226.70 26.93, 22.11 (x122) 16.73 (x122) 22.89 (x39) 3.44 (x6) 7.15 (x5) 0.96 0.49 117
```

(stretch, us, busy time of TensorE, its loads, VectorE, ScalarE and GpSimd, granted clock, DMA share, GB/s). The 122 matmuls are the same; 1.5 us lie between them. In the other two boundaries it is 2.9.

**Numbers of maxima: the step that failed most plainly.** "Empties a block that ScalarE limits" was half of a trade whose other half was put at the same size. +2 was forecast; by D it is +15, known to some 9. The blocks that got a third unit paid 1.1 to 1.4 us in each of eight sections, 10 of the 15, and the emptied one gave nothing in the unmasked sections. What it gave in masked ones, where no kernel with it has the slow subtraction of experiment 4, was not measured by itself.

**Row of pair 6: a wait exchanged for another.** In masked sections the maxima end on VectorE at the very point to which the row was moved: 2.6 us of waiting for the row became 2.4 to 2.55 for VectorE. The forecast saw that they end later and took half a microsecond off; it should have followed VectorE to the end of the last one. In unmasked sections the gain was there, 6 us in the changed kernel and 8 in experiment 12.

**Unmasked boundaries: won in the maxima, lost around them.** From the first maximum to the transposed ones the three boundaries won 4.5, 5.7 and 5.1, near the 6.2 forecast. The wait for the stacked pair ahead of them, forecast to stay at 2.75, became 3.11, 3.76 and 3.72. From the transposed maxima to the first exponential they went from 15.9, 14.1 and 9.9 to 15.6, 16.3 and 11.6, although two transposes had left that stretch. The step that failed: the forecast left the turn of the loop at its 3.45 and the row's trip as it was. Inside the loop it was TensorE's turn that grew, to 6.67 and 5.23, with the row already in; what lengthened it is not shown. Outside it was the row, late by 2.6: with the fourth transpose a 1 MB store went ahead of it on its own queue, and the forecast had counted the DMAs that moved steps issue for masks and inputs, not this one. Experiment 8 moves the store and wins 7.8 a boundary, but more than half of that lies ahead of the row, where the wait for the stacked pair went and the low clock behind it. The forecast had taken that wait as given.

**Earlier norms: half.** The forecast took 4.0 of waiting (its own rows give 4.33 less 0.5, 3.8) and 2.8 of clock. In the changed kernel the wait for context tiles is still 1.95, 1.21 and 1.87, and V to K is 3.1, 3.5 and 2.4 shorter. The output projection itself takes 27.2 to 27.8, as before (27.5), though the granted clock is 1.00 from 2134 to 2161: the waits for VectorE's sums in the output units took the place of the low clock.

**Rival 2 (chain and waits dearer) pointed the right way** at 4448 and was 40 short; rival 4 (rows too late) never came near: in pairs 1 to 4 TensorE waited for the row three times, for 0.16, 0.54 and 0.54 us, in pairs that were up to 1.1 longer, and the new waits for the bank were 0.17 to 0.21, nine times, where the forecast had 0.7. (By its own numbers a trip of 6.8 gives 4515 and not 4510.) The forecast's 0.96 for faster by more than 0.2% held by a hair, at 0.23% with an interval of 0.16 to 0.30, and not by its sum: the opening alone wins 20 us, and all the rest together loses. Its range did not hold. It ignored that the terms hang together: the row of pair 6, the norms and the boundaries each assumed that a wait taken away is not replaced, and it was.

## What to carry to other kernels

When a step is moved ahead of a latency-critical transfer, list what it issues on that transfer's queue: a 1 MB store just ahead of an 8 KB row made the row 3 us late. Then see whether that transfer comes last there: in two boundaries of three the loop's turn came later still. A wait that "stays" is a place for work: a unit and four transposes ahead of the stacked pair took away over 3 us of waiting and the low clock behind it. For each wait that goes, write down which engine reaches that point next and when; moving a row to the place where its maxima end won nothing in the masked sections. And test the parts of a bundle singly: here the bundle won 9 us, its opening alone 20, and its good parts with a corrected order 101 (4394.5 against 4495.6, ratio 0.9783, interval 0.9764 to 0.9803), faster than both kernels.

## What the runs showed of the hardware

**VectorE and GpSimd.** The 0.18 that became 2.15 with a shift of a third of a microsecond is the sharpest case of what the forecast cited. By the Trainium skill (SBUF — State Buffer, Who interferes with whom) the port pair is an exclusive lock; the trace agrees, as VectorE's instruction ends with GpSimd's, while its mask-and-reduce on PSUM runs unhindered beside the same additions at 1.23 to 1.27. So a small instruction's time depends on which engine came first; in experiment 4 such rows go with some 9 of the 14 us by which the same steps were slower.

**ScalarE's turn of a loop.** From its last instruction of a turn to the first of the next are 5.4 to 5.6 at the shortest (after, first masked boundary; before, both unmasked ones) and up to 9.5 (experiment 8). The longest one seen in a masked boundary of the changed kernel (9.51 from its last computation, 8.0 from the end of its last DMA issue):

```profile
2705.07 1.28 ACT L1159 ACT_TABLE_LOAD   x1 [9.51 <-issue]
```

TensorE had its scores ready at 2699.7 and waited 6.7. Before the change ScalarE's last work in a masked boundary was the row, so the turn lay beside the row's trip. The long gaps stand where six transfers of 256 KB and often a 1 MB store are in flight; taking the store away (experiment 10) left 8.1 to 8.8. What stretches the gap stays open, as does whether the transfers are its cause at all.
